# First attention's scores moved into the second pass of two query tiles, and the first half's cross attention moved beside the second pass of the other two

## The chip, the cores and the metric

The kernel runs on all eight cores of one Trainium2 chip. Two cores share one sequence of the batch of four: each computes the whole 512 tokens of its sequence up to the second layer's self attention, and then only its own 256 tokens. The cores do not talk to each other. The time is that of one execution in device microseconds, of the slowest of the eight cores; it is given as the median of several runs. A profile records one execution, with a span for each core from its first to its last instruction.

## The reference

Two decoder layers with the normalisation after each residual sum, on x of shape (4, 512, 256), with a context of 64 tokens for each sequence. All is float32.

```python
x = layernorm(x + attention0(x))           # 16 heads, causal; a head takes 32 consecutive tokens as its rows
x = layernorm(x + cross0(x, ctx))          # 16 heads of 16 columns, 64 keys, mask all False
x = layernorm(x + experts0(x))             # shared expert and 8 routed ones, 2 of 8 weighted by sqrt(softplus)
x = layernorm(x + attention1(x))           # one head, softmax over the query axis
x = layernorm(x + window_cross1(x, ctx))   # rotary, keys within 64 positions back
x = layernorm(x + experts1(x))             # SwiGLU, shared and 8 routed experts
# attention0: x = (x @ W + b).reshape(B, 16, 512, 48); q, k, v = split(x, 3)
#   softmax(q @ k.T / sqrt(512) + causal) @ v, reshaped back, @ W_out + b_out
# cross0: scores = einsum('bhqd,bhkd->bhqk', qh, kh) / 4; softmax(where(mask, -inf, scores)) @ vh, @ Wo.T + bo
```

The reshape in the first attention means that head h sees the 32 tokens 32h to 32h + 31, and makes of each 16 rows of 16 numbers: 512 rows in each head. Four heads fill the 128 partitions, so a "tile" t below (0 to 3) is 128 tokens or four heads.

## The kernel before

**First attention.** Each head has 512 rows of queries and of keys, 16 long. The kernel takes the scores twice. In the first pass it computes queries by keys to find each row's maximum (`score`, line 408 on, then `hide_later`, which adds the causal mask by a small bf16 matmul, then `maxima` on VectorE, line 1202). A *group* is one tile and one block of 128 query rows; groups run 0 to 15, group 4t + g being tile t with g + 1 blocks of keys, so its matmuls have 128 to 512 columns. Each group has four matmuls, one for each head, and each uses 32 rows of TensorE's array. `turn_maxima` (443) and `put_maxima` (1212) then fold a tile's 512 maxima into its queries. In the second pass `shifted` (451) computes keys by queries with the maximum already subtracted, ScalarE takes the exponential (`exponent`, 833), GpSimd clears what lies above the diagonal (`keep`, 1003), and `weighted` (465) multiplies by the values, four heads in four column tiles of the array. Here group 4t + kb is tile t and key block kb, with 512 down to 128 columns. VectorE divides by the sums (`attended_in`, `attended_out`, 1218 on), and `turn_sums` (475) with ScalarE's `turned_sums` (842) writes the result, features by tokens, into `XT`. The semaphore a_sat counts the tiles that are ready there.

Scores of the first pass go round three PSUM banks (0 to 2), those of the second through banks 4 to 6, bank 7 gathers the weighted sums, and bank 3 takes transposes. `RING = 3` in the waits stands for this. `fill` (427) and `fill_first` are idle bf16 matmuls of 512 columns that only keep TensorE busy.

**The order.** Groups 0 to 4 of the first pass are taken while queries and keys are still being projected. Then comes one loop over n = 0 to 11 (line 671): the second pass of group n, matmul by matmul beside the scores of group n + 5, four different groups of 32 array rows at a time. Group 11 has no scores beside it.

After the loop the tokens are two *halves* of 256, h = 0 and 1. For each half, each engine has a generator (`half(h)`) that yields between steps; `interleave` (101) runs the two in the order that `ORDER` (88) writes out, one character for a step of one half. So each engine's queue is fixed, and an instruction that waits holds up all behind it on that engine. The second half's generator begins with the second pass of tile 3 (`last_tile`, 487), which therefore runs beside the first half's output projection (526), the projection of the context to keys and values (`context`) and the first normalisation.

**Cross attention of layer 0.** Keys are laid out block diagonally (`kb[0]`, made at line 1154): for a block of 128 features, 8 heads by 64 keys, zero outside a head's own 16 features. For each half there are four blocks u (two token tiles by two feature blocks). Score u is one full matmul of 512 columns (555), into bank 0 or 1 of the half's four banks. VectorE adds the mask's penalty (1290), takes the maximum of each head (1294) and subtracts it (1296), ScalarE exponentiates (877), TensorE turns the weights into bank 2 (564), ScalarE copies them (885), TensorE multiplies by the values into bank 3 (575), VectorE divides (1306). The half then turns the result, projects it (585), adds, normalises, turns (590), takes the router's logits (597), and goes through nine experts (`feature_major` at 606 and the product at 615), with gates on VectorE and ScalarE between. ScalarE loads another function table for the gate's logarithm and loads the former one again behind it. Then come the second layer's projections for queries, keys and values of its self attention, whose matmuls over both halves start at line 707.

Of the kernel before, what the change touches and what calls it, by code (L numbers as in the profile page):

```python
# [17 lines left out]
F32 = mybir.dt.float32  # L18
# [14 lines left out]
NE = 8  # L33
# [13 lines left out]
LEAD = NJ + 1  # L47
SCORE_ORDER = (2, 3, 0, 1)
Q_BANK = (0, 1, 3, 3)
FILLERS = 1  # L50
# [21 lines left out]
def offsets(cols):  # L72
    at, out = 0, {}
    for name, n in cols.items():
# [15 lines left out]
          "0011111111111111111101011000101110001010100110000011111001101011011000010010010000100111011000011100"  # L90
          "11110111110100001011111"),
    "act": (
          "111111111111111111000110100001110011011101000001001110010110011111000111"),
    "pool": (
          "001111101100110101"),
    "dve": (
          "00100000100001011000110101100101010010001001000011100001001111011000011101011011110110110010111"),
# [3 lines left out]
def interleave(engine, half):  # L101
# [12 lines left out]
    "pe_scored": {"x_s": 2 * HN, "e_h": NE + 1},  # L114
# [23 lines left out]
def decoder(nc, x, ctx_in, mask, weights, rows, cols, consts, b2rows, xt, f0, experts, out):  # L138
    with ExitStack() as ctx:
# [49 lines left out]
        sc = [r[:, 0:1024].rearrange("p (u h k) -> p u h k", u=2, k=SK) for r in r_b]  # L189
# [28 lines left out]
        bank = [ctx.enter_context(nc.psum_tensor(f"bank{i}", [P, 512], F32)) for i in range(8)]  # L218
# [56 lines left out]
        with nc.Block() as block:  # L275
# [53 lines left out]
            def _(pe):  # L329
# [12 lines left out]
                def context():  # L342
# [4 lines left out]
                    pe.wait_ge(s["a_sat"], 3)  # L347
# [86 lines left out]
                def scores(group_):  # L434
                    for j in (0, 2):
# [4 lines left out]
                        if group_ == NJ:  # L440
                            fill(HPT * group_ + j + 2)

                def turn_maxima(t):
                    pe.wait_ge(s["a_mx"], HPT * NJ * (t + 1))
                    if t == 0:
                        pe.wait_ge(s["a_qr"], NT)
                    elif t >= 2:
                        pe.wait_ge(s["a_sat"], t - 1)
                    tr(bank[3][:, 0:P], nm[t % 2][:], ident).then_inc(s["a_nt"], 1)

                def shifted(t, kb_, i, fill_first=False):
                    m = HPT * (NJ * t + kb_) + i
                    if kb_ == 0 and i == 0:
                        pe.wait_ge(s["a_qm"], t + 1)
                    if m >= RING:
# [19 lines left out]
                def turn_sums(t):  # L475
                    pe.wait_ge(s["a_sa"], t + 1)
                    if t == NT - 1:
                        pe.wait_ge(s["a_ex"], HPT * GROUPS)
                        to = bank[5]
                    else:  # L480
                        pe.wait_ge(s["a_qm"], t + 2)
                        to = bank[3]
# [4 lines left out]
                def last_tile():  # L487
                    t = NT - 1
                    for kb_ in range(NJ):
                        for i in range(HPT):  # L490
                            yield
                            shifted(t, kb_, i, fill_first=i % 2 == 0)
                            if i == 1:
                                yield
                                weighted(NJ * t + kb_ - 1)
                        if kb_ == 2:
                            yield
                            turn_sums(t - 1)
# [3 lines left out]
                    turn_sums(t)  # L502
# [1197 lines left out]
```

## Time and profile before

| | |
|---|---|
| three runs | 353.03, 352.34, 349.36 us; median 352.34 us |
| the profiled execution | 350.1 us |
| its span, slowest core (core 5) | 348.6 us |
| spans of cores 0 to 7 | 345.4, 339.6, 338.7, 342.7, 345.5, 348.6, 340.4, 343.0 us |
| mean granted TensorE clock, cores 0 to 7 | 0.951, 0.980, 0.981, 0.965, 0.951, 0.941, 0.979, 0.965 |
| TensorE busy on core 5 | 301.7 us (87%) |
| VectorE busy | 199.8 us (57%) |
| ScalarE busy | 129.0 us (37%) |
| GpSimd busy | 124.6 us (36%) |

A busy time counts an instruction from its start to its modelled end, and consecutive matmuls overlap at their ends; what a step really costs TensorE is therefore better read from the start of one to the start of the next. The time of the execution is the span and about 1.5 us around it.

### The profile page before, as it was taken

The page shows a single profiled execution, that of the slowest core. Times are in us where ns is not written, and L with a number is a line of the kernel's source. Part 1 is how long each engine was busy: PE and PEld are TensorE (multiplying, and loading weights), DVE is VectorE, ACT ScalarE, POOL GpSimd, SP SyncE. Part 2 cuts the span into 40 slices and gives each one's busy share as a digit, 9 for nine tenths or more (in the row PEclk, how much of TensorE's full clock was granted, in tenths as well). Part 3 has the DMA queues.
Part 4 walks back from the last instruction along what each step waited for, and adds up shares of the span by engine and source line. Part 5 has one row for each costly group of instructions (what it writes and reads, how often), then busy time and mean ns, then how long its engine had stood idle before and what let it go on. Part 6 is the DMA issues. An engine that isn't in the chain of part 4 may idle for free.

```text
span 348.6 us, 6444 instructions; the slowest of 8 cores (338.7 to 348.6 us)
## 1 busy us (share of the span) xinstructions
PE 301.7 (87%) x1799; PEld 214.2 (61%) x1799; DVE 199.8 (57%) x500; ACT 129.0 (37%) x313; POOL 124.6 (36%) x148
## 2 busy tenths in 40 slices
PE   2899999999998698887979979897778989999991
PEld 1354424343436555865768757754358979999981
DVE  3356226555515679535777773353347986677763
ACT  1012133534341134402664311220116657777750
POOL 3434012212232210012430010015018989999961
PEclk9999559999999899767899999999999999999997
DMA  6997000000000000000000041004004646666200
GB/s 155 325 292 285 9 0 3 2 1 2 1 2 0 3 0 0 1 2 0 0 3 0 1 161 52 0 2 135 0 2 138 188 136 185 185 179 195 77 12 30
DMA packets 13969, 24.08 MB, mean 69 GB/s; under 512 B 2088, under 2 KB 8304, under 8 KB 13552
## 3 DMA queue, kind: packets, MB, share of 16 engines
q1 hardware_dynamic: 13936, 23.68, 22.6%
q8 instruction: 16, 0.26, 0.3%
q14 instruction: 17, 0.14, 0.1%
HBM read 23.41 MB, written 0.26 MB: 68 GB/s over the span
## 4 chain that ended last, share of the span: by engine, by line
PE 64%; DVE 16%; issue 10%; ACT 4%; POOL 2%; DMA 2%; DVEq 1%; SPq 1%; ACTq 0%; POOLq 0%
PE bank L462 6%; PE bank L773 6%; PE bank L775 6%; PE bank L774 6%; PE bank L416 5%; PE bank L334 5%; PE bank L471 3%; PE bank L615 3%; PE bank L339 3%; PE bank L431 2%; PE bank L424 2%; PE bank L395 2%; PE bank L707 2%; DMA W<-in_weights 2%; DVE stats L1105 2%
## 5 line engine op out<-in xcount | busy, mean ns | idle before, releaser
L1080 POOL TENSOR_TENSOR w13l<-fbuf,w13h 128x512 fp32r<-128x512 f32 x36 | 49.2, 1370 | 10.9 <-ACT w13h L943 10.2
L1209 DVE TENSOR_REDUCE nm<-bank 128x1 f32<-128x128 f32 (+3 forms) x64 | 28.4, 484 | 31.4 <-PE bank L424 31.3
L773 PE MATMUL bank<-XTh,w13h 128*128 128x256 f32 x144 | 40.9, 284 | 1.8 <-DVE XTl L1523 1.8
L774 PE MATMUL bank<-XTh,w13l 128*128 128x256 f32 x144 | 40.7, 283 | 0.0
L775 PE MATMUL bank<-XTl,w13h 128*128 128x256 f32 x144 | 40.7, 283 | 0.0
L416 PE MATMUL bank<-r_a 32*128 32x128 f32 (+3 forms) x128 | 36.4, 515 | 1.0 <-DVE nm L1209 0.5
L462 PE MATMUL bank<-r_a 32*128 32x512 f32 (+3 forms) x128 | 32.0, 520 | 0.7 <-ACT r_d L829 0.7
L1085 POOL TENSOR_TENSOR w2l<-fbuf,w2h 128x256 fp32r<-128x256 f32 x36 | 28.0, 780 | 3.3 <-ACT w2h L949 3.3
L773 PEld LDWEIGHTS bank<-XTh,w13h 128*128 128x128 f32 x144 | 27.6, 192 | 2.0 <-issue 2.0
L774 PEld LDWEIGHTS bank<-XTh,w13l 128*128 128x128 f32 x144 | 27.6, 192 | 0.0
L775 PEld LDWEIGHTS bank<-XTl,w13h 128*128 128x128 f32 x144 | 27.6, 192 | 0.0
L1571 DVE TENSOR_TENSOR hml<-r_c,hmh 128x256 fp32r<-128x256 f32 x36 | 26.8, 744 | 0.3 <-ACT hmh L980 0.3
L1578 DVE SCALAR_TENSOR_TENSOR r_c<-r_c,bank 128x256 f32<-128x256 f32 x36 | 15.0, 418 | 19.5 <-ACT r_c L973 19.1
L773 PE MATMUL bank<-w2h,hmh 128*128 128x256 f32 x72 | 20.7, 288 | 3.8 <-POOL w2l L1085 3.8
L973 ACT ACTIVATE r_c<-bank 128x256 f32<-128x256 f32 x36 | 13.8, 383 | 25.5 <-PE bank L775 20.7
L1015 POOL TENSOR_SCALAR veps<-mv 128x2 f32<-128x2 f32 x6 | 1.3, 219 | 61.1 <-DVE mv L1108 61.1
L839 ACT ACTIVATE r_b<-bank 128x512 f32<-128x512 f32 (+1 forms) x32 | 14.7, 489 | 21.4 <-PE bank L462 21.0
L943 ACT ACTIVATE w13h<-fbuf 128x512 fp32r<-128x512 f32 x36 | 22.2, 621 | 0.0
L615 PE MATMUL bank<-fbuf,r_b 128*128 128x256 f32 x72 | 19.7, 401 | 2.7 <-DVE r_b L1383 2.6
L774 PE MATMUL bank<-w2h,hml 128*128 128x256 f32 x72 | 20.4, 283 | 0.0
L775 PE MATMUL bank<-w2l,hmh 128*128 128x256 f32 x72 | 20.4, 283 | 0.0
L334 PE MATMUL bank<-XT,fbuf 128*128 128x256 f32 x72 | 19.9, 409 | 0.5 <-DVE lg L1322 0.5
(219 smaller groups left out, 630.3 us busy)
## 6 DMA issues: line engine op xcount, KB each, us to landing
fbuf<-in_experts SPq DMA_DIRECT2D x36, 256.0 KB, 2.8
fbuf<-in_experts SPq DMA_DIRECT2D x36, 128.0 KB, 2.6
fbuf<-in_f SPq DMA_DIRECT2D x1, 2304.0 KB
W<-in_weights SPq DMA_DIRECT2D x1, 1544.0 KB, 21.8
W<-in_weights SPq DMA_DIRECT2D x1, 1280.0 KB, 10.9
W<-in_weights SPq DMA_DIRECT2D x1, 776.0 KB, 13.1
BR<-in_rows SPq DMA_DIRECT2D x1, 516.0 KB, 16.7
XT<-in_xt SPq DMA_DIRECT2D x2, 256.0 KB, 5.6
```

Source lines behind the costliest of these rows:

```text
L334: last = mm(dst, wt[:, k, m0:m0 + P], rhs[:, k, :], start=(k == 0), stop=(k == KC - 1))
L416: mm(bank[n % RING][:, 0:P * (g + 1)], Q2[t][heads(i), g * P:(g + 1) * P], K2[t][heads(i), 0:P * (g + 1)], start=True, stop=True)
L462: mm(bank[4 + m % RING][:, 0:S - P * kb_], K2[t][heads(i), P * kb_:P * (kb_ + 1)], Q2[t][heads(i), P * kb_:S], start=True, stop=True).then ...
L615: last = mm(m_[2 + n % 2][:, t * D:(t + 1) * D], hx[h][:, n % 2, t * P:(t + 1) * P], fbuf[:, n, D:2 * D], start=True, stop=True)
L773: mm(dst, lh, rh, start=start, stop=False, skip_group_check=True)
L774: mm(dst, ll, rh, start=False, stop=False, skip_group_check=True)
L775: return mm(dst, lh, rl, start=False, stop=stop, skip_group_check=True)
L943: A(w13h[:, c % N13], raw13[:, c % NR], ACT.Copy).then_inc(s["f_13h"], 1)
L1080: pool.tensor_tensor(w13l[:, c % N13], raw13[:, c % NR], w13h[:, c % N13].bitcast(F32), ALU.subtract)\
L1085: pool.tensor_tensor(w2l[:, c % N2], raw2[:, c % NR], w2h[:, c % N2].bitcast(F32), ALU.subtract)\
L1209: V.tensor_reduce(nm[t % 2][:, at_:at_ + 1], bank[n % RING][:, 0:cols], AX.X, ALU.max)\
L1571: V.tensor_tensor(hml[:, c % NM, :], hmF[:, c % NM, :], hmh[:, c % NM, :].bitcast(F32), ALU.subtract)\
```

## The change

The loop that pairs second pass and scores runs over eight groups instead of twelve (`EARLY = 8`). All scores are taken in it: `SCORED_WITH` names for each n the group scored beside it and, for n = 2, 4 and 6, a further one scored behind it by itself (`scores(more, fill)`). The second pass of tiles 2 and 3 (`last_tiles`, groups 8 to 15) now opens the second half's generators on TensorE, ScalarE, GpSimd and VectorE. The first half needs only tiles 0 and 1, so its whole attention part can stand beside these groups: `ORDER` lays its output projection and the context beside groups 8 to 11, its turn, query projection and scores beside 12 and 13, and its weights, weighted sums and output projection beside 14 and 15. Each of these eight groups has one `fill_first` instead of two, and the first two `shifted` of groups 9 to 13 and 15 are separated by steps of the first half. The second half's output projection, cross attention and experts follow behind, beside the first half's experts: on VectorE, for instance, the second half's four blocks of cross attention stand between the first half's expert 0 and expert 1, with the two parts of the first half's gate among them; on TensorE the second half's first expert stands behind the first half's last one.

The scores of cross attention change their form for both halves: for each block u, instead of one matmul with 128 rows and 512 columns, four matmuls of 32 rows and 128 columns, each for two heads and into a bank of its own; all four blocks are issued in one step. VectorE adds the penalty with one instruction that reads 128 columns of each of the four banks, for all four blocks before the first maximum. For that the PSUM banks are one tensor, and `sc` holds four blocks instead of two. The weights are turned into bank 0 or 1 in alternation, and the two token tiles' weighted sums go to two banks.

```diff
-LEAD = NJ + 1
+EARLY = GROUPS // 2
+SCORED_WITH = ((5,), (6,), (7, 8), (9,), (10, 11), (12,), (13, 14), (15,))
+SUM_BANK = (3, 3, 5, 5)
+SUMS_AT = HPT * (GROUPS - 2) + 2
...
 ORDER = {
     "pe": (
-          "0011111111111111111101011000101110001010100110000011111001101011011000010010010000100111011000011100"
-          "11110111110100001011111"),
+          "1111101100111101010101110111110110011101111111010110001000111101011101011010001111101101010010000010"
+          "10101010111110111111110101101000111111"),
...
-                def last_tile():
-                    t = NT - 1
-                    for kb_ in range(NJ):
+                def last_tiles():
+                    for n in range(EARLY, GROUPS):
+                        t, kb_ = divmod(n, NJ)
                         for i in range(HPT):
                             yield
-                            shifted(t, kb_, i, fill_first=i % 2 == 0)
+                            if HPT * n + i == SUMS_AT:
+                                turn_sums(2)
+                                yield
+                            shifted(t, kb_, i, fill_first=i == 0)
...
+                    yield
+                    pe.wait_ge(*at(h, "x_qt", 2))
+                    pe.wait_ge(s["c_kb0"], 2)
+                    for u in range(2 * HN):
+                        t, k = divmod(u, 2)
+                        for i in range(4):
+                            last = mm(m_[i][:, u * P:(u + 1) * P], qT[h][32 * i:32 * i + 32, k, t * P:(t + 1) * P],
+                                      kb[0][32 * i:32 * i + 32, k, 2 * i:2 * i + 2, :], start=(u == 0), stop=True,
+                                      skip_group_check=True)
+                    last.then_inc(g["x_s"], 1)
...
-                for n in range(GROUPS - NJ):
+                for n in range(EARLY):
                     t, kb_ = divmod(n, NJ)
-                    ahead = n + LEAD
+                    ahead = SCORED_WITH[n][0]
...
+                    for more in SCORED_WITH[n][1:]:
+                        scores(more, fill)
+                turn_maxima(3)
                 interleave("pe", half)
...
+                    for u in range(2 * HN):
+                        yield
+                        if u == 0:
+                            v.wait_ge(*at(h, "x_s"))
+                        V.tensor_tensor(sc[h][:, u].rearrange("p (i a) k -> p i a k", a=2),
+                                        psum[:, 4 * h:4 * h + 4, u * P:(u + 1) * P].rearrange("p i (a k) -> p i a k", a=2),
+                                        pen[:, HN * h + u // 2, :].unsqueeze(1).unsqueeze(1).to_broadcast([P, 4, 2, SK]),
+                                        ALU.add).then_inc(g["x_sm"], 1)
+                    for u in range(2 * HN):
+                        yield
+                        mx = nmax[h][:, 8 * (u % 2):8 * (u % 2) + 8]
+                        if u == 0:
+                            v.wait_ge(*at(h, "x_sm", 2 * HN))
+                        own.mark(V.tensor_reduce(mx, sc[h][:, u], AX.X, ALU.max))
+                        own.wait()
+                        V.tensor_tensor(sc[h][:, u], sc[h][:, u], mx.unsqueeze(2).to_broadcast([P, 8, SK]), ALU.subtract)\
+                            .then_inc(g["x_sub"], 1)
```

## Rows read from the trace of the kernel before

**Rows 1.** The page: TensorE's granted clock in 40 slices of core 5.

```profile
PEclk9999559999999899767899999999999999999997
```

**Rows 2.** View of line 707 on cores 2, 0, 5: durations, first and last start.

```profile
L707 PE MATMUL bank<-r_a x32: 379/379/454, 209.8 to 216.5; 128*128 128x256 f32 x32
...
L707 PE MATMUL bank<-r_a x32: 379/379/454, 214.8 to 221.6; 128*128 128x256 f32 x32
...
L707 PE MATMUL bank<-r_a x32: 379/379/454, 219.6 to 226.4; 128*128 128x256 f32 x32
```

**Rows 3.** Windows, core 5: stretch, length, busy PE PEld DVE ACT POOL, clock, DMA.

```profile
76.50:91.20 14.70, 14.07 (x110) 5.76 (x109) 7.97 (x18) 6.14 (x16) 3.25 (x8) 1.00 0.00 1
91.20:113.30 22.10, 20.25 (x128) 10.85 (x126) 8.35 (x29) 6.96 (x19) 7.15 (x13) 1.00 0.00 1
...
122.30:140.50 18.20, 15.17 (x72) 9.51 (x73) 15.17 (x25) 7.62 (x15) 1.26 (x1) 0.98 0.00 0
```

**Rows 4.** Chain of waits, core 5: start, us, what; second half's last expert product.

```profile
201.37 1.12 PE bank L615 x4
```

**Rows 5.** Timeline of TensorE, first stage: start, us, engine, line, operands, records.

```profile
17.56 0.79 PE L416 MATMUL bank<-r_a 32*128 32x128 f32 x4 [0.39 <-ACT r_a L824]
...
19.57 1.08 PE L386 MATMUL bank<-W,XT 128*128 128x256 f32 x4
...
30.74 1.13 PE L416 MATMUL bank<-r_a 32*128 32x512 f32 x4
...
34.12 0.91 PE L403 MATMUL bank<-K,r_b 128*128 128x128 f32 x4
```

**Rows 6.** Timeline of TensorE, tile 3's second pass and the projection behind it.

```profile
93.30 1.13 PE L462 MATMUL bank<-r_a 32*128 32x512 f32 x4
94.36 0.43 PE L471 MATMUL bank<-r_c,r_d 128*32 128x128 f32 x8
...
98.12 1.06 PE L471 MATMUL bank<-r_b,r_d 128*32 128x512 f32 x8 [0.25 <-POOL r_b L1007]
...
99.44 0.92 PE L462 MATMUL bank<-r_a 32*128 32x384 f32 x4
100.29 0.39 PE L460 MATMUL bank<-causalb,identb 128*128 128x512 bf16 x1
...
113.34 1.96 PE L339 MATMUL bank<-W,XT 128*128 128x256 f32 x8
```

**Rows 7.** Groups of instructions, core 5: operation, count, busy us, mean ns, idle before.

```profile
L575 PE MATMUL bank<-vb,r_c 128*128 128x34 f32 x64 | 9.4, 304 | 1.0 <-DVE r_a L1306 1.0
L555 PE MATMUL bank<-kb,r_a 128*128 128x512 f32 x16 | 8.5, 632 | 0.0
L564 PE MATMUL bank<-K,r_c 128*128 128x128 f32 x32 | 5.5, 297 | 2.2 <-ACT r_c L885 1.2 <-ACT r_c L877 0.9
L1290 DVE TENSOR_TENSOR r_b<-bank,pen 128x512 f32<-128x512 f32 x8 | 5.5, 684 | 1.4 <-PE bank L555 1.4
L1200 DVE STREAM_TRANSPOSE r_d<-bank 128x512 f32<-128x512 f32 x4 | 4.2, 1053 | 6.8 <-PE bank L395 6.8
```

**Rows 8.** Timeline of TensorE: second pass beside scores, all of 128 columns.

```profile
57.23 0.47 PE L462 MATMUL bank<-r_a 32*128 32x128 f32 x2
```

**Rows 9.** Timeline of core 5: from the residual sum to the next turn, first half.

```profile
152.96 0.69 DVE L1244 TENSOR_TENSOR X<-bank,X 128x512 f32<-128x512 f32 x1 [2.85 <-PE bank L339]
...
157.12 0.60 PE L510 MATMUL bank<-K,X 128*128 128x128 f32 x4
```

**Rows 10.** Timeline of TensorE, the experts of layer 0: products (L615).

```profile
170.18 1.11 PE L615 MATMUL bank<-fbuf,r_b 128*128 128x256 f32 x4
...
173.07 1.10 PE L615 MATMUL bank<-fbuf,r_b 128*128 128x256 f32 x4
...
179.58 1.10 PE L615 MATMUL bank<-fbuf,r_b 128*128 128x256 f32 x4 [1.82 <-DVE r_b L1383]
...
183.11 1.89 PE L615 MATMUL bank<-fbuf,r_b 128*128 128x256 f32 x8
```

More of the change, by code:

```diff
@@ L217, in decoder @@
         otw = otok[0][:, 0, :]
-        bank = [ctx.enter_context(nc.psum_tensor(f"bank{i}", [P, 512], F32)) for i in range(8)]
+        psum = ctx.enter_context(nc.psum_tensor("psum", [P, 8, 512], F32))
+        bank = [psum[:, i, :] for i in range(8)]
         M = (bank[0:4], bank[4:8])
@@ L432, in fill, with scores @@
                                start=True, stop=True)
-                def scores(group_):
+                def scores(group_, between=None):
                     for j in (0, 2):
@@ new lines, in weigh @@
+                    def weigh(b_):
+                        t, k = divmod(b_, 2)
+                        pe.wait_ge(*at(h, "x_pt", b_ + 1))
+                        for pr in range(4):
+                            to = (4 * k + pr) * 2 * (DH + 1)
+                            last = mm(m_[3 - t][:, to:to + 2 * (DH + 1)], ptb[h][:, b_ % 2, pr * P:(pr + 1) * P],
+                                      vb[0][:, 4 * k + pr, :, :], start=True, stop=True)
+                        last.then_inc(g["x_pv"], 1)
@@ L1029, in half @@
                     if h == 1:
-                        for n in range(GROUPS - NJ, GROUPS):
+                        for n in range(EARLY, GROUPS):
                             yield
@@ L1067, in _ @@
                     keys_and_values(t)
-                for n in range(GROUPS - NJ):
+                for n in range(EARLY):
                     keep(n)
@@ new lines, in half @@
+                    for t in range(HN):
+                        yield
+                        v.wait_ge(*at(h, "x_pv", 2 * t + 2))
+                        sums = m_[3 - t][:, 0:H * (DH + 1)].rearrange("p (h e) -> p h e", e=DH + 1)
+                        over = rinv[h][:, H * (t % 2):H * (t % 2) + H].unsqueeze(2)
+                        own.mark(V.reciprocal(over, sums[:, :, DH:DH + 1]))
+                        own.wait()
+                        V.tensor_tensor(otok[h][:, t, :].rearrange("p (h e) -> p h e", e=DH), sums[:, :, 0:DH],
+                                        over.to_broadcast([P, H, DH]), ALU.mult).then_inc(g["x_on"], 1)
```

196 lines of the change are left out of this document (80 added, 116 removed).

## The prediction, made before the change was timed

> **What bounds the kernel now.** I read the views from coarse to fine. The slices of the span come first, for TensorE's clock [rows 1]: between the load of the weights and the last mixture of experts the granted clock sinks twice, in the fifth and sixth slice (35 to 52 us, some of it at 1.2 instead of 2.4 GHz) and in the 17th to 20th (139 to 174 us). Cores differ: the first matmuls of the second layer's attention (line 707, the first point at which both token halves must be finished) start at 209.8 us on core 2, 214.8 on core 0 and 219.6 on core 5 [rows 2]. Nothing behind line 707 is touched by the change, so I carry the sum to that point and compare it with these three starts. Core 5 is the profiled core: span 348.6 us, run 350.1 us, 2.2 us below the median of the runs shown, 352.34 us.
>
> The windows come second [rows 3], the first cut where group 8's second pass begins. From 76.5 to 91.2 us (second pass of groups 8 to 11 beside the scores of 13 to 15) TensorE is busy 14.07 of 14.7 us. From 91.2 to 113.3 us (second pass of groups 12 to 15, the first half's output projection, the context) it is 20.25 of 22.1. From 122.3 to 140.5 us (cross attention of both halves) VectorE is busy 15.17 of 18.2 us, and TensorE follows it. So the change takes work bound by VectorE and lays it beside work bound by TensorE, in which VectorE is busy 8.35 of 22.1 us. What this costs elsewhere is the question. One mark more from the chain of waits: the second half's last expert product starts at 201.37 us [rows 4].
>
> **Stage 1, until all scores are taken.** At 76.5 us the second pass of groups 0 to 7 is over, and groups up to 12 are scored. The new order must by then have scored 13 to 15 too. It does so by scoring three groups alone (8, 11, 14), with no second-pass matmul in the other row groups. Groups scored alone stand in the first stage [rows 5]: four scores of 128 columns take 17.56 to 19.57 = 2.0 us, of 512 columns 30.74 to 34.12 = 3.4 us; 384 columns lie between, I take 2.8. Sum 8.2 us. Those had no filler; the new ones have two each of at most 0.39 us [rows 6], partly in the wait for the maxima: 8.2 to 10.5 us, I take 9.2. The pairs regroup (9 instead of 8 beside group 3, 15 instead of 12 beside group 7, and so on): over the eight steps the wider of the two products grows by 256 columns, in two pairs each, 0.8 us. The last maxima are now turned with nothing behind them; two reductions and a transpose stand open, an estimated 1.9 us from the 0.68 us of a VectorE pass over 512 elements [rows 7]. Second pass of tiles 2 and 3 begins at 76.5 + 9.2 + 0.8 + 1.9 = 88.4 us. Before, tile 2's second pass was finished too at 91.2: 2.8 us are won and four groups are owed.
>
> **Stage 2, second pass of eight groups beside the first half.** Here TensorE's list decides. The 22.1 us of [rows 3] contain four groups, output projection and context, stalls included, with eight fillers; the new stage has one filler a group, so minus 4 x 0.39: 20.5. The other four groups, from [rows 6]: a pair of shifted scores takes 1.06 us at 512 columns (93.30 to 94.36), 0.85 at 384 (99.44 to 100.29), by the same slope 0.64 and 0.43 at 256 and 128, twice each, 5.96; weighting 1.06 at 512 and 0.43 at 128, 3.0 for the tile; four fillers 1.6; together 10.5. In the new order the first pair of six groups (9 to 13 and 15) is torn apart by work of the first half; a single costs what a pair costs, since a pair's two run side by side: 0.85 + 0.64 + 0.43 + 1.06 + 0.85 + 0.43 = 4.3. Cross attention of the first half adds half of the weight transposes (5.5 / 2) and of the weighting (9.4 / 2) [rows 7], 7.4 us; two projections, 1.96 us for the like at 113.34 [rows 6]; two turns of 0.6 (the like at 157.12 [rows 9]); and the scores. Those, in row tiles, have no row of their own. A pair of 128 columns in two row groups, with two scores in the other two, lasts 0.47 us at 57.23 [rows 8]; four rounds of 0.5 are 2.0. The far end is two at a time, 0.79 us a pair [rows 5], 6.3 in all; before, four full matmuls took 8.5 / 2 = 4.2 [rows 7]. I take 2.0, as the row at 57.23 is the same operation in the same row groups. Together 14.5, less 1.5 for the cold part of those rows: 13. Stage 2: 20.5 + 10.5 + 4.3 + 13 = 48.3 us; without stalls about 45.5, with the stalls of [rows 3] on all of it 51. The cross attention of the first half is projected out by 88.4 + 48.3 = 136.7 us, where before it was added at 152.96 [rows 9]: 16 us won for this half. The second half's first output projection ends 2 us later, at 138.7; it began at 113.34 [rows 6]: 23 us lost for the other.
>
> In the Trainium skill, "TensorEngine Tiling (Array Packing)", Key Properties, a change of the tiling mode drains TensorE, which speaks against torn pairs. The trace agrees in kind: behind a pair of 384 columns the next full matmul starts 0.85 us after it, 0.2 more than three quarters of 0.87 us, what a product of 512 float32 columns takes in a run of full matmuls [rows 10]. If each of the six torn pairs drained twice more, stage 2 would be 6 x 2 x 0.2 = 2.4 us longer.
>
> **Stage 3, second half's cross attention beside the first half's experts.** Normalisation lies open: from the add to the next turn 152.96 to 157.12 = 4.2 us [rows 9]. So the second half is turned at 143, its queries are projected by 147, and its scores stand at 149.9, behind the first half's logits and first expert. Then VectorE's queue decides: four adds, four maxima with subtraction, in between two pieces of the first half's gate, and only then the first half's second expert, for which TensorE's next product waits. A block took 18.2 / 8 = 2.3 us before [rows 3]; four are 9.1; with 2.4 for the gate and 0.4 for the expert 161.8. TensorE has about 13 us of work in these 23, so the old stall comes back in another place. The four-bank add is one instruction of 512 elements as before; its price lies between 0.68 us (one bank) and 1.05 (VectorE's transpose of 512 elements, the slowest read of a bank here) [rows 7]; I take 0.68; the other end adds 1.5 us a half. From 161.8 both engines are full until the second half's second turn, 14.5 us: 176.3. Then TensorE has the logits, nine experts of the second half, the last of the first and its bias product, 23 us at 0.87 for each product (1.89 for two, the last one's end included [rows 10]), plus 1.8 for the hole that the second half's gate made (179.58 [rows 10]) and 1.5 for smaller waits: the last expert product starts at 202.6. Before it was 201.37 [rows 4]: all that the first half won is given back. The tail from there to line 707 was 18.2 us; the first half's projections now lie ahead of it, which saves 3.0: line 707 starts at 217.8 us.
>
> **The sum.** Against core 5 (219.6) this is 1.8 us earlier; but core 5 lost some 5 us in the second sink of the clock, and my sum assumes 2.4 GHz there. Against core 0 (214.8), which like my sum has only the first, it is 3.0 us later. The slowest of eight cores counts, and the thin stretch of 149 to 162 us invites the second sink as the old one did. I lean to core 5 two to one, as it is the slowest core that is timed: 0.2 us earlier than before, within the error of every term. I forecast **no change: 352.0 us**, on the median of the runs.
>
> **Rivals.**
> *Faster:* the density of stages 2 and 3 keeps the clock up. For it: the second sink follows the stretch bound by VectorE, and the slowest core is one that has it. Against: the new order keeps such a stretch. It saves the 4.8 us between core 5 and core 0 [rows 2], 1 us of fillers hidden in stage 1, and 2.8 in a stage 2 without stalls: 352.0 - 8.6 = 343.4; half of it gives 347.7. Chance 0.35.
> *Slower:* the second half, now alone in its experts, is paced by ScalarE, VectorE and its gate. This decides if its products come more than about 2 us apart. For it: where the first half ran nearly alone, its second and third product were 2.9 us apart, 170.18 to 173.07 [rows 10], not 1.74. Against: that was beside the gate. If the second half's last six experts keep that pace: 6 x 1.15 = 7 us, 359. Chance 0.28.
> *The row tiles do nothing by themselves:* VectorE needs 2.3 us a block and TensorE's old score 8.5 / 8 = 1.1 [rows 7], so behind VectorE the 2 us saved are idle time. This holds for the second half in my forecast; for the first it would undo 2 of 48 us, inside the forecast.
>
> **How the numbers follow.** No change (within 1%, 348.8 to 355.9, about what a measurement of this kernel can tell) 0.37; faster 0.35; slower 0.28. The forecast's own range, from the ends of the terms (stage 1 -1 to +1.3, stage 2 -2.8 to +2.7, add 0 to +1.5, clock -3 to +3), is 346 to 358, as they will not all lie at the same end, and without the far end of the row tiles. The faster case reaches to 343.4, the slower to 359 and a little beyond; the range that leaves out 2 in 10 is 342.5 to 361.
>
> **What would show it.** Stage 1: the last turn of maxima near 88 us on a core with the first sink of the clock, near 82 without. Stage 2: the first half's cross attention projected near 136.7, row-tiled scores in about 2 us. Stage 3: holes of TensorE and a lower granted clock between 149 and 162 us while VectorE subtracts; second half's products about 1.8 us apart. Wrong: if line 707 starts below 210 us on every core, the second half's delay was hidden and I over-counted stage 3; above 224, its experts run at the pace of ScalarE and VectorE.

## The result: 391 us, a ninth slower, where no change was forecast

The changed kernel takes 391.0 us (median of four runs, 390.83 to 391.42) against 350.85 us for the kernel before on the same chip (349.35 to 353.03). The ratio is 1.114, with a 95% interval from 1.108 to 1.121. The forecast was 352.0 us, with a range that ended at 361. It was wrong by 39 us.

Left out of all times and ratios below, where nothing else is said, are runs in which the cores of one die were slower than those of the other at a lower clock, and runs more than 1.5% above the fastest of the same kernel; the views of runs 2, 3, 5, 6, 8, 10 and 11 are of such a run and are read core by core.

First the page of the changed kernel, core 0: the span, TensorE's busy tenths and its granted clock in 40 slices of 9.7 us.

```profile
span 389.3 us, 6520 instructions; the slowest of 8 cores (380.1 to 389.3 us)
...
PE   2999999998999999959599888889777998999991
...
PEclk9999589777555555786857999999999999999998
```

The clock strip of before [rows 1] has two short dips. Here there is a trough: six slices in a row at 5 (the 11th to the 16th), then 5 to 8 up to the 22nd. In those six slices every busy digit of TensorE is 9. The next view is the windows of core 0: stretch, length, busy PE, PEld, DVE, ACT, POOL with their counts, granted clock, DMA share.

```profile
93.00:100.00 7.00, 7.00 (x22) 2.89 (x22) 2.47 (x11) 2.17 (x4) 0.81 (x2) 0.50 0.00 1
100.00:120.00 20.00, 20.00 (x64) 10.24 (x62) 4.35 (x14) 3.00 (x7) 2.12 (x5) 0.50 0.00 0
120.00:140.00 20.00, 20.00 (x58) 9.56 (x58) 5.23 (x13) 4.18 (x11) 2.88 (x5) 0.50 0.00 1
...
180.00:200.00 20.00, 15.28 (x93) 13.17 (x91) 12.89 (x35) 10.52 (x20) 2.91 (x1) 0.76 0.00 1
200.00:220.00 20.00, 18.43 (x79) 15.66 (x79) 10.29 (x26) 5.16 (x13) 2.20 (x3) 0.78 0.00 1
```

From 93 to 140 us TensorE is never idle and never above 1.2 GHz, half its clock. All eight cores show 0.50 from 100 to 130 us. Before, the same engine was busy 20.25 of 22.1 us between 91.2 and 113.3 at 1.00 [rows 3].

What stands ahead of that stretch is shown by TensorE's timeline of core 0 (start, us, engine, line, operands, records; in brackets the idle time before and who ended it).

```profile
90.62 0.29 PE L429 MATMUL psum<-causalb,identb 128*128 128x128 bf16 x2
92.50 0.35 PE L456 MATMUL psum<-K,nm 128*128 128x128 f32 x1 [1.59 <-DVE nm L1231]
92.73 0.58 PE L469 MATMUL psum<-causalb,identb 128*128 128x512 bf16 x1
93.25 2.08 PE L471 MATMUL psum<-r_a 32*128 32x512 f32 x4
...
98.13 2.08 PE L344 MATMUL psum<-W,XT 128*128 128x256 f32 x4
...
100.99 1.64 PE L471 MATMUL psum<-r_a 32*128 32x384 f32 x2
...
108.41 1.65 PE L471 MATMUL psum<-r_a 32*128 32x384 f32 x4
```

The hole is the open turn of the last maxima: 1.59 us in which TensorE waits for VectorE. Every core has it (1.54 to 1.59 us, starting between 81.6 and 93.7 us), and on seven cores the clock is at 0.50 right behind it. On core 2 it is at 0.50 from 88 us, ahead of the hole, so there something else started the fall. The pair of 512 columns behind it takes 2.08 us; before it took 1.13 [rows 6]. Everything after it is doubled in the same way, the output projection's four full-array matmuls too (2.08 us at 98.13; at the full clock 1.13, as run 10 shows for the same step). The two last rows show a torn single (two records) at the price of a whole pair (four records).

Stage 3 has holes of its own, in the same timeline: two waits for normalised values (the first half's second turn, the second half's first), and the wait for the second half's first exponentials.

```profile
173.12 0.63 PE L521 MATMUL psum<-K,X 128*128 128x128 f32 x4 [2.84 <-DVE X L1134]
175.52 1.09 PE L521 MATMUL psum<-K,X 128*128 128x128 f32 x4 [1.78 <-DVE X L1134]
...
182.44 1.17 PE L563 MATMUL psum<-kb,r_a 32*128 32x128 f32 x32
...
190.36 0.63 PE L575 MATMUL psum<-K,r_c 128*128 128x128 f32 x4 [3.96 <-ACT r_c L899]
```

The last mark is the first matmul behind both halves, line 707 before and line 726 now (durations, first and last start).

```profile
L726 PE MATMUL psum<-r_a x32: 379/379/454, 260.4 to 267.1; 128*128 128x256 f32 x32
```

It starts at 260.4 us, against 219.6 before [rows 2]. From there to the end of the span are 128.9 us; before they were 129.0 (348.6 - 219.6). So all of the loss lies ahead of this line. Against the forecast of 217.8 it is 42.6 us late, by stages: stage 1 4.3 (92.7 in place of 88.4); stage 2, to the end of the second half's first output projection, 77.6 in place of 50.3, so 27.3; stage 3 90.1 in place of 79.1, so 11.0.

### The profile page after: what moved, and what is told of

The parts are those of the page before. It is cut to its first block, busy times and chain, and to the rows that moved or that the text cites. A ratio compares the mean times of both kernels' runs of the same rounds, so it can differ in the third digit from the quotient of the medians.

```text
span 389.3 us, 6520 instructions; the slowest of 8 cores (380.1 to 389.3 us)
## 1 busy us (share of the span) xinstructions
PE 341.8 (88%) x1847; PEld 233.1 (60%) x1847; DVE 200.0 (51%) x500; ACT 129.7 (33%) x313; POOL 124.5 (32%) x148
## 4 chain that ended last, share of the span: by engine, by line
PE 72%; DVE 11%; issue 7%; ACT 3%; POOL 2%; DMA 2%; DVEq 1%; SPq 0%; ACTq 0%; POOLq 0%
PE psum L471 11%; PE psum L421 6%; PE psum L339 6%; PE psum L792 5%; PE psum L794 5%; PE psum L793 5%; PE psum L480 5%; PE psum L631 3%; PE psum L344 3%; PE psum L583 3%; PE psum L429 2%; PE psum L400 2%; PE psum L726 2%; PE psum L436 2%; DMA W<-in_weights 2%
## 5 line engine op out<-in xcount | busy, mean ns | idle before, releaser
L1102 POOL TENSOR_TENSOR w13l<-fbuf,w13h 128x512 fp32r<-128x512 f32 x36 | 49.1, 1367 | 10.9 <-ACT w13h L965 10.0
L471 PE MATMUL psum<-r_a 32*128 32x512 f32 (+3 forms) x128 | 49.0, 712 | 0.8 <-ACT r_d L848 0.7
L1231 DVE TENSOR_REDUCE nm<-psum 128x1 f32<-128x128 f32 (+3 forms) x64 | 28.3, 484 | 36.0 <-PE psum L429 36.0
L792 PE MATMUL psum<-XTh,w13h 128*128 128x256 f32 x144 | 40.9, 284 | 1.8 <-DVE XTl L1544 1.8
L793 PE MATMUL psum<-XTh,w13l 128*128 128x256 f32 x144 | 40.7, 283 | 0.0
L794 PE MATMUL psum<-XTl,w13h 128*128 128x256 f32 x144 | 40.7, 283 | 0.0
L421 PE MATMUL psum<-r_a 32*128 32x128 f32 (+3 forms) x128 | 39.4, 533 | 0.7 <-ACT r_a L843 0.3
L471 PEld LDWEIGHTS psum<-r_a 32*128 32x128 f32 x128 | 18.1, 266 | 18.4 <-issue 18.1
L792 PEld LDWEIGHTS psum<-XTh,w13h 128*128 128x128 f32 x144 | 27.6, 192 | 2.0 <-issue 2.0
L793 PEld LDWEIGHTS psum<-XTh,w13l 128*128 128x128 f32 x144 | 27.6, 192 | 0.0
L794 PEld LDWEIGHTS psum<-XTl,w13h 128*128 128x128 f32 x144 | 27.6, 192 | 0.0
L421 PEld LDWEIGHTS psum<-r_a 32*128 32x128 f32 x128 | 16.9, 210 | 8.7 <-issue 7.9
L965 ACT ACTIVATE w13h<-fbuf 128x512 fp32r<-128x512 f32 x36 | 22.1, 621 | 0.0
```

Of the source, the lines that this page charges most:

```text
L421: mm(bank[n % RING][:, 0:P * (g + 1)], Q2[t][heads(i), g * P:(g + 1) * P], K2[t][heads(i), 0:P * (g + 1)], start=True, stop=True)
L471: mm(bank[4 + m % RING][:, 0:S - P * kb_], K2[t][heads(i), P * kb_:P * (kb_ + 1)], Q2[t][heads(i), P * kb_:S], start=True, stop=True).then ...
L792: mm(dst, lh, rh, start=start, stop=False, skip_group_check=True)
L793: mm(dst, ll, rh, start=False, stop=False, skip_group_check=True)
L794: return mm(dst, lh, rl, start=False, stop=stop, skip_group_check=True)
L1102: pool.tensor_tensor(w13l[:, c % N13], raw13[:, c % NR], w13h[:, c % N13].bitcast(F32), ALU.subtract)\
```

## Experiments

Theories: the loss is the clock, as the order is thin (second-pass matmuls on 32 rows with one filler a group, pairs torn); it is the clock, as the hole lets it fall; the order itself is longer, and the clock a by-product. Every expectation spells out the ones it names, by its own letters.

**1. More fillers in the thin order, or none of the hole.** Two fillers a group in place of one:

```diff
-                            shifted(t, kb_, i, fill_first=i == 0)
+                            shifted(t, kb_, i, fill_first=i % 2 == 0)
```

> The changed kernel with two fillers in each of the groups 8 to 15 instead of one, as before the change. In the changed kernel the granted clock is 0.50 on every core from 93 to 140 us. Theory A (the clock stays down because the second pass, torn into single 32-row matmuls, gives the array too little to do, and each full-array filler adds to it): the clock comes back for a good part of that stretch, and the time falls from 391 to 360-375 us. Theory B (one hole of TensorE at 91.0 to 92.5 us drops the clock, and the stretch behind it cannot bring it up again, whatever the fillers): still 0.50 from 93 to 140, and the time is 391 to 395, as eight more fillers of 0.3 to 0.6 us stand on the path. Theory C (the clock is an effect and the order itself is slow): 390 or more.

Measured: 379.4, 383.4 and 384.1 us, ratio 1.089 (1.077 to 1.101). On all eight cores the clock is still at 0.50 behind the hole (on cores 0, 3, 5 and 7 ahead of it already), but it comes back: between 110 and 130 us it is 0.65 to 1.00, where the changed kernel has 0.50. The clock does what the first theory said; its 360 to 375 us are missed by 4 to 9. Windows of core 0:

```profile
93.00:110.00 17.00, 15.76 (x44) 6.02 (x44) 5.49 (x19) 3.54 (x7) 3.24 (x7) 0.50 0.00 0
110.00:130.00 20.00, 20.00 (x108) 10.44 (x104) 7.58 (x20) 5.94 (x16) 4.26 (x9) 0.95 0.00 1
...
170.00:190.00 20.00, 15.27 (x65) 13.73 (x64) 11.69 (x32) 9.79 (x17) 2.91 (x1) 0.67 0.00 0
```

Eight bf16 matmuls more, and 7 to 12 us less. The cold spell of stage 3 (0.67) is untouched.

**2. The hole bridged**, by eight fillers into a free bank while VectorE reduces:

```diff
                         scores(more, fill)
+                pe.wait_ge(s["a_ex"], HPT * EARLY - RING + 1)
+                for _ in range(8):
+                    mm(bank[4 + HPT * EARLY % RING][:, :], identb[:], causalb[:]..., start=True, stop=True)
                 turn_maxima(3)
```

> The changed kernel with eight fillers ahead of the turn of the last maxima, in the hole at 91.0 to 92.5 us. Theory A: the clock falls a little later all the same, 0.50 over most of 95 to 140, 388 to 392 us. Theory B: the clock is 1.00 at 93 us and stays near it, and the time falls to 352-362 us, the sum that the prediction made at full clock.

Measured: 375.0 us in one run, and 382.6 to 383.4 us in the other five. The clock from 93 to 110 us is up to 0.62 to 0.91, but on most cores it falls again later. Windows of core 5:

```profile
93.00:110.00 17.00, 17.00 (x85) 9.17 (x85) 7.83 (x27) 5.21 (x11) 2.94 (x7) 0.88 0.00 0
110.00:130.00 20.00, 20.00 (x91) 9.73 (x91) 4.39 (x11) 5.73 (x14) 3.29 (x6) 0.59 0.00 1
```

So the hole starts the fall on most cores; without it the torn order lets the clock fall by itself, only later. Neither range came true, 352 to 362 us for the hole as the one cause or 388 to 392 for the order.

**3. A filler ahead of every one of the 32 second-pass matmuls:**

```diff
-                            shifted(t, kb_, i, fill_first=i == 0)
+                            shifted(t, kb_, i, fill_first=True)
```

> The changed kernel with a filler ahead of each of the 32 second-pass matmuls of groups 8 to 15, 24 more than in the changed kernel. At full clock they cost TensorE 24 x 0.22 to 0.32 = 5 to 8 us. Theory A: the clock is above 0.9 from 95 to 140 us, the first half's cross attention is projected by 145 us instead of 165, and the time is 355 to 365 us. Theory B: the clock stays at 0.50, and the time is 391 + 24 x 0.4 = 400 us. Theory C: the clock is up, but the time is still above 380.

Measured: none of the six runs can be compared; the lowest is 383.5 us. The fillers cost time, but six of eight cores are at 1.00 from 110 us on, and from 130 to 150 us all eight are at 0.99 or 1.00. Stage 3 is cold here too (0.57 to 0.83 between 170 and 190 us). This says that fillers hold the clock once it is up. A clock that is up and a time above 380 us was the mark of the third theory, the longer order; as the clock is low behind the hole and in stage 3, it does not decide, and run 10 does.

**4. The kernel before with half its fillers:**

```diff
-                            shifted(t, kb_, i, fill_first=i % 2 == 0)
+                            shifted(t, kb_, i, fill_first=i == 0)
```

> The kernel before with one filler instead of two in each of the groups 12 to 15; all else as before. Theory A in its simplest form (the number of fillers a group decides): the clock falls in the stretch from 91 to 113 us, which was at 1.00, and the time rises by 5 to 10 us. Theory A with the tearing as the main cause, and theory B: no fall, and the time is within 1% of before or about 1 us less, as four fillers of 0.3 us are gone.

Measured: 355.1, 355.7 and 357.6 us, ratio 1.018 (1.009 to 1.027). Four fillers removed make the old kernel about 6 us slower (3 to 9 by that interval). Core 5 shows it in the stretch of tile 3's second pass (windows); other cores fall elsewhere, most of them more deeply than before between 140 and 150 us.

```profile
70.00:90.00 20.00, 19.37 (x142) 8.53 (x137) 11.24 (x32) 8.10 (x21) 5.07 (x11) 1.00 0.00 1
90.00:100.00 10.00, 9.66 (x37) 2.74 (x35) 0.93 (x3) 3.52 (x8) 2.83 (x7) 0.60 0.01 2
100.00:113.00 13.00, 13.00 (x63) 9.38 (x61) 3.70 (x11) 1.90 (x7) 2.45 (x4) 0.52 0.00 0
```

Before, the whole of 91.2 to 113.3 us was at 1.00 on that core [rows 3]. These four fillers are what the prediction booked as 1.6 us saved.

**5. Fillers in stage 3 as well**, with the bridge and two fillers a group: nine, ten and seven fillers where TensorE waits for the turns and the first exponentials. Of the edits only one place is shown:

```diff
                             pe.wait_ge(*at(h, "x_sm", 2 * HN))
+                            if h == 1:
+                                for _ in range(10):
+                                    mm(m_[0][:, :], identb[:], causalb[:]..., start=True, stop=True)
                         pe.wait_ge(*at(h, "x_ex", b_ + 1))
```

> The changed kernel with eight extra full-array filler matmuls in the hole ahead of the second half's first second-pass group, two fillers in place of one ahead of each second-pass group of the second half, and fillers in the three places where TensorE waits in stage 3 (nine ahead of the second half's turned input of the cross attention, ten ahead of the second half's turned weights, seven ahead of each half's turned input of the experts). Theory A (the order is as long as the prediction's sum when the clock is held up, and the loss is the clock's): the added fillers cost at most 8 us of TensorE, stage 2 ends (last second-pass scores) before 145 us on every core, mean granted clock at 0.94 or above, time 353 to 363 us. Theory C (the order itself is longer, the clock is a by-product): the clock is at 0.93 or above and the time is still over 370 us. If the fillers do not hold the clock: mean clock below 0.91 and 372 us or more, and nothing is decided on C.

Measured: 364.4 us in one run. In the profiled run two cores kept the clock at 0.970 and 0.965 and have spans of 350.4 and 350.5 us; the slowest had 0.904 and 370.3. Between 190 and 210 us all eight cores show 1.00. The range of 353 to 363 is missed by 1.4 us, because the clock was not held on every core.

**6. The torn pairs joined.** Only TensorE's written order changes: in groups 8 to 15 each second matmul of a pair stands directly behind its first.

```diff
-sh9.0' aout1 c_tp sh9.1' WT8' ... sh10.0' ck1 sh10.1' ... sh12.0' xt1 sh12.1' ...
+sh9.0' sh9.1' aout1 c_tp WT8' ... sh10.0' sh10.1' ck1 ... sh12.0' sh12.1' xt1 ...
```

(The order is written out as steps in place of its digits; sh9.0' is the first shifted score of group 9, aout1, c_tp, ck1 and xt1 are steps of the first half.)

> The changed kernel with the torn pairs of second-pass scores put together again in TensorE's order (the second matmul of a pair directly behind the first, all other steps in their order; the other engines' orders as they were). If the tearing is what thins TensorE's work so that the clock falls: granted clock between 100 and 140 us above 0.7 on most cores and 375 us or less. If tearing costs only its own time: the clock between 100 and 140 us stays at 0.50, some ten single matmuls less at 0.2 to 0.4 us each, so 386 to 390 us. If nothing hangs on it: 390 to 392 us.

Measured: 376.3, 376.5 and 377.8 us, ratio 1.078 (1.073 to 1.084). That is 14 us less for six pairs joined, where the sum had 4.3 for them; the 375 us of the first theory are missed by 1 to 3. Behind the hole the clock is still at 0.50 on all eight cores (93 to 96 us), but it is back at 0.97 or above on every core from 113 to 130 us. Windows of core 0:

```profile
93.00:110.00 17.00, 17.00 (x78) 8.45 (x78) 4.55 (x12) 4.96 (x11) 2.95 (x7) 0.65 0.00 0
110.00:130.00 20.00, 18.63 (x134) 9.75 (x134) 12.04 (x26) 8.58 (x21) 5.06 (x9) 1.00 0.00 1
```

**7. The cross scores on the full array**, as before the change, all else as changed:

```diff
-                        for i in range(4):
-                            last = mm(m_[i][:, u * P:(u + 1) * P], qT[h][32 * i:32 * i + 32, k, ...], kb[0][32 * i:32 * i + 32, k, ...], ...)
+                        last = mm(m_[u][:, :], qT[h][:, k, t * P:(t + 1) * P], kb[0][:, k, :, :], start=True, stop=True)
```

> The changed kernel with the cross attention's scores as in the kernel before (one full-array matmul of 512 columns for each tile and head group, one bank each, against masked keys) in place of the 32-row tiles; everything else, the order too, as changed. Theory A: the row tiles have no part in the loss; the full-array matmuls take 1 to 2 us more for each half, 390 to 395 us, and the clock between 100 and 140 us is 0.50 as it was. Rival (matmuls on 32 rows pull the clock down, the cross scores' too): the clock is up after 140 us, and the time 380 us or less.

Measured: 391.4, 391.8 and 394.6 us, ratio 1.123 (1.115 to 1.132), and a clock of 0.50 to 0.52 from 100 to 140 us on all eight cores. The row tiles have no part in the loss; they are worth 0 to 4 us, which the two intervals do not tell from nothing.

**8. The kernel before with the row tiles alone**: its own first attention and order, with the new scores, adds and banks of the cross attention. VectorE's order in that stretch was written anew: four adds of a half, then its maxima and subtractions.

> The kernel before with the row-tiled cross scores, the four-bank add and the two banks each for turned weights and weighted values alone; first attention and the second half's order as before. Theory A: within 4 us of before (347 to 355 us), as the row tiles shorten TensorE's scores by 1 to 2 us a half where VectorE is the later one. Rival (the row tiles thin TensorE's work and the clock sinks from 140 us on): mean clock 0.02 or more lower on most cores and 358 us or more. Rival (the row tiles are the gain that the new order swallows): 345 us or less.

Measured: 366.7 us in one run, ratio 1.056 (1.040 to 1.072): a miss of the first theory, which had 347 to 355, and the mark of its rival (the row tiles thin TensorE's work, 358 or more) is met. All eight cores have 0.50 from 130 to 150 us. Whether the row tiles did this, run 11 asks.

**9. The bridge and the joined pairs together**, one filler a group as changed: only stage 2 is mended.

> The changed kernel with the bridge of eight fillers in the hole ahead of the second half's first second-pass group and the torn pairs joined, one filler a group as changed: only stage 2 is mended. Theory A (two causes in stage 2: the hole starts the fall of the clock, the torn and thin order holds it there; a third, separate spell lies in stage 3): granted clock 0.9 or above from 93 to 130 us on most cores, last second-pass scores before 138 us, stage 3 still at 0.6 to 0.7 between 160 and 190 us, time 364 to 373 us. Rival (one cause is enough, the joined order without the hole makes nothing more): 375 to 379 us, as with the pairs joined alone. Rival (a cold stage 2 is what makes stage 3 cold): 360 us or less.

Measured: 366.5 us in one run, the profiled one. On all eight cores the clock is 1.00 from 100 to 113 us. Windows of core 4:

```profile
93.00:110.00 17.00, 16.10 (x107) 9.44 (x106) 9.22 (x25) 5.53 (x15) 5.12 (x10) 1.00 0.00 1
110.00:130.00 20.00, 18.14 (x140) 11.50 (x141) 9.54 (x17) 10.60 (x23) 2.89 (x7) 0.94 0.00 1
130.00:150.00 20.00, 15.21 (x82) 11.82 (x84) 9.57 (x31) 3.42 (x10) 6.05 (x8) 0.72 0.00 1
150.00:170.00 20.00, 15.26 (x82) 13.47 (x78) 12.83 (x33) 9.40 (x17) 2.91 (x1) 0.71 0.00 0
```

With runs 2 and 6 this makes a table of four: torn with the hole 390.9, hole bridged 375.0 (382.6 to 383.4 in the other five runs), pairs joined 376.3 to 377.8, both 366.5 us. The joined pairs take 13 to 15 us off alone and 8 to 17 behind the bridge; the bridge takes 8 to 16 off alone and 10 to 11 behind the joined pairs. Stage 3 stays cold by itself, as the first theory had it.

**10. Everything that held the clock**: run 5 with the pairs joined, and fillers in the third and fourth group of scores.

```diff
-                scores(2)
+                scores(2, fill)
...
-                scores(3)
+                scores(3, fill)
```

> The changed kernel with everything that held the clock up so far: bridge, two fillers a group, fillers at the waits of stage 3, pairs joined, and two more fillers each in the third and fourth group of scores of stage 1. Theory A: clock 0.95 or above on nearly all cores, the slowest core's span under 356 us, time 350 to 360 us: the order is worth what the sum said, and no gain over the kernel before is left. Rival (C, the order itself is longer): clock 0.95 or above and still over 365 us. If one die or a core still sinks, 360 to 375 us with the other cores at 346 to 352 us.

Measured: 360.9 and 365.1 us, ratio 1.034 (1.016 to 1.051). In each run some cores fall and others don't: in the first of these two the spans go from 341.7 us at a clock of 0.996 to 359.2 us at 0.933. Core 4 of the profiled run kept its clock from 80 us on (343.4 us, 0.986 over the span). Its windows:

```profile
93.00:110.00 17.00, 16.42 (x105) 9.72 (x103) 8.92 (x25) 5.54 (x15) 5.16 (x10) 1.00 0.00 1
110.00:130.00 20.00, 17.83 (x152) 10.92 (x148) 9.52 (x17) 10.45 (x25) 3.30 (x8) 1.00 0.01 1
130.00:150.00 20.00, 16.94 (x117) 12.09 (x111) 13.79 (x43) 6.44 (x13) 5.21 (x7) 1.00 0.00 1
150.00:170.00 20.00, 18.67 (x108) 15.28 (x107) 15.28 (x40) 9.20 (x20) 3.86 (x3) 1.00 0.00 1
```

and its line 736, which answers to line 707:

```profile
L736 PE MATMUL psum<-r_a x32: 379/379/455, 214.5 to 221.2; 128*128 128x256 f32 x32
```

This settles the theory that the loss is the order's own length: with the clock up, the line starts at 214.5 us, within the 209.8 to 219.6 of before [rows 2]. But nothing is won either. The best cores of this order have 341.7 and 342.0 us at 0.996, the kernel before 338.7 at 0.981: with its fillers the order is some 3 us longer.

**11. The kernel before with all four scores and adds first, but without row tiles:**

> The kernel before with all four cross scores of a half at once, in full-array matmuls, all four adds ahead of the maxima, and two banks each for turned weights and weighted values: what the kernel before with row tiles had, without the row tiles. If the 32-row matmuls are what pulled the clock to 0.50 between 130 and 150 us there: the clock in that stretch at 0.7 or above and 349 to 356 us. If the wait for the first exponentials behind four adds (3.1 us, twice) pulled it down: 0.50 there as well and 363 to 372 us.

Measured: 365.7 us in one run, within 1 us of the 366.7 of run 8. By the time, one run each, it was not the 32 rows in run 8. The clock is less plain: six cores show 0.71 to 0.76 from 130 to 150 us, above the 0.7 that was to speak for the row tiles, but five have 0.50 or 0.51 right behind it (150 to 161 us). The two kernels share the wait for the first exponentials. TensorE's waits (line, for whom: us in total, times, longest) on core 2, between 113 and 165 us, and the window from 130 us, run 8 first:

```profile
PE psum L564 <- ACT r_c L882: 5.9, 3, 3.1
```

```profile
130.00:150.00 20.00, 17.08 (x80) 16.16 (x81) 11.60 (x22) 7.70 (x14) 0.00 (x0) 0.50 0.00 1
```

and the one without row tiles:

```profile
PE psum L561 <- ACT r_c L879: 7.4, 3, 3.8
```

```profile
130.00:150.00 20.00, 15.80 (x80) 14.86 (x79) 12.16 (x22) 7.21 (x13) 0.00 (x0) 0.61 0.00 0
```

Before, with VectorE handing out one block at a time, the same wait on core 2 was this:

```profile
PE bank L564 <- ACT r_c L877: 0.9, 2, 0.7
```

The clock of the cross attention was then 0.98 on core 5 [rows 3]. Holes of 3.1 and 3.8 us, a clock of 0.50 or 0.61, and 14 to 18 us more: that the holes pulled the clock down is the likely reading, and no run bridged them. How much of this is the order that I wrote for VectorE, and how much any order with the adds first, was not separated.

**12. The kernel before with fillers where its slowest core falls** (behind scores, ahead of weighted values, at two turns of each half):

```diff
-                        if group_ == NJ:
+                        if NJ - 2 <= group_ <= NJ:
                             fill(HPT * group_ + j + 2)
...
+                    for _ in range(6):
+                        mm(m_[2][:, :], identb[:], causalb[:]..., start=True, stop=True)
                     pe.wait_ge(*at(h, "ln1_done"))
```

> The kernel before with fillers where its slowest core's clock sinks: two more each behind the third and fourth group of scores of stage 1, two ahead of the third and fourth weighted values of each half, four ahead of the turned outcome and six ahead of the experts' turned input of each half. If the clock is what separates the cores of the kernel before (338.7 us at 0.981 on one core against 348.6 us at 0.941 on another): all cores at 0.97 or above and 341 to 347 us. If the fillers cost as much as they give: 348 to 353 us. If the sinking of the clock just moves to another place: 350 us or more with cores below 0.95.

Measured: 352.6 and 352.9 us, against 349.5 to 352.0 before in the same call. Two cores reach 339.5 and 339.9 us at 0.991, but another falls at 90 to 113 us, where no core of the kernel before did, and ends at 351.1. The falls move; the slowest of eight cores is no faster. No kernel of this study beats the one before.

## Why the prediction failed, step by step

**The step that failed is the clock term.** The sum "assumes 2.4 GHz", and allowed -3 to +3 us for that. Line 707 came 42.6 us later than the sum, and the clock is what cost it: in the profiled run of run 10, six cores (1 and 3 to 7) have 1.00 in every window from 93 to 230 us, and on each of them stage 2 takes 49.1 us, where the sum said 50.3, and stage 3 takes 80.1 or 80.2, where it said 79.1. TensorE's timeline of core 1 shows the first filler of group 8 and the second half's first output projection, and a view of line 736 the end of stage 3:

```profile
88.61 0.38 PE L468 MATMUL psum<-causalb,identb 128*128 128x512 bf16 x1
...
135.74 1.95 PE L343 MATMUL psum<-W,XT 128*128 128x256 f32 x8
...
L736 PE MATMUL psum<-r_a x32: 379/379/454, 217.9 to 224.6; 128*128 128x256 f32 x32
```

That this core meets the 217.8 us of the sum is luck: stage 1 ends between 85.2 and 92.4 us on the six, and their line 736 starts at 214.5 to 221.6. The run also has joined pairs and eight more fillers in stage 2. With the 4.3 us of the torn pairs out and eight times 0.31 us for the fillers in (88.61 to the next matmul at 88.91, or 89.24 to 89.55 in the changed kernel), the sum for its stage 2 would be 48.5 us, an estimate. So the list of work was right to a few us, and the clock at which it would run was not.

Three places in the text led there. First, in stage 2 four fillers fewer were booked as 1.6 us saved. Their effect on the clock was put at nothing: run 4 puts it at about 6 us in the old order. Second, the torn pairs were costed at 4.3 us, as singles that cost what a pair costs. That is right as far as it goes (1.64 against 1.65 us); but joining them gave 14 us, most of it clock. Third, the hole ahead of group 8 was costed at its own 1.9 us. It is 1.59 us, and bridging it gave 8 to 16 us in the torn order and 10 to 11 in the joined one.

**The rival "faster" argued the wrong way round.** It held that density keeps the clock up, density being TensorE's busy share. The busy share of stage 2 rose to 20.00 of 20 us, and the clock was at 0.50. In the Trainium skill, "TensorE: Matmul & The Clock Gate", Part 1, the gate is set by how busy the engine has recently been, and busy work brings the full rate back. As the profile counts busy, this trace disagrees: 47 us of it did not bring the clock back. The same page's section on HAM oscillation has waits between bursts of matmuls (for a DMA, in its example) send the clock down; there the trace agrees in kind, with 1.59 us ahead of the fall at 93 us, and 3.96 in stage 3, though the first of these is shorter than the waits of the page's example.

**The rival "slower" had the sign, not the cause.** It let ScalarE and VectorE pace the second half's experts, for 359 us. The mark given for it, line 707 above 224 us, was passed on every core (251.2 to 260.4), but for another reason. A mark that two mechanisms can pass does not tell them apart.

**Stage 1** held with the clock up: the last turn of maxima was to come near 82 us on a core without the first sink; cores 5 and 1, at 1.00 from 20 to 80 us, start group 8 at 83.5 and 84.4. The others, which sank more or less between 20 and 90 us, start it at 87.0 to 95.5; with the first sink 88 was forecast, and core 0, which had that sink and 0.74 between 70 and 90 us, starts it at 92.7.

**Stage 3** had its stall where the text put it: TensorE waits 3.96 us at 190.36 while VectorE subtracts, and the clock is 0.76 around it. What was missed is the clock behind this wait and behind the normalisation's holes (2.84 and 1.78 us): core 0 has 0.73 from 170 to 180 us and 0.58 and 0.57 from 190 to 210. The stage took 11.0 us more than forecast; with fillers there and the clock held (run 10) it takes 80.1 or 80.2 us, where 79.1 were forecast.

**Small terms.** Row-tiled scores: 1.17 us in place of 2.0 a half. The four-bank add: two in 1.28 us, so 0.64 in place of 0.68. That the row tiles do nothing by themselves fits run 7 (0 to 4 us) and, in the old order, the times of runs 8 and 11. What a torn pair costs by drains (the 2.4 us of the prediction) no run told apart from the clock.

## What to carry to other kernels

Before summing TensorE's work at one clock, ask of every stage what its granted clock will be, and look for it in the nearest stage that has such work: count the fillers that a change takes away, the holes that it opens, and the pairs that it tears, and put a price on each by a run of the old kernel with only that taken away (here four fillers, about 6 us). A busy digit of 9 beside a clock digit of 5 is not an engine at its limit, but one at half speed. Where eight cores run the same program, the time is that of the core that fell, so a median core's sum is not the forecast.

## What was not expected of the hardware

The clock of TensorE stayed at 0.50 on all eight cores from 100 to 130 us, on core 0 from 93 to 140 us, with the engine busy without a gap. Fillers (two a group, between 110 and 130 us) or joined pairs (by 113 us on most cores) brought it back, with the same second-pass matmuls around them. What in the torn order held it down, the single matmuls on 32 rows or the rows of other work between them, stays open. So does why, in one run of one program, one core falls and another doesn't (341.7 to 359.2 us in run 10).
